# Orthonormal basis by a blocked QR on VectorE, skew matrix in four rounds, and a new order of work in three transformer layers

### What does this kernel compute?

```python
U, _ = jnp.linalg.qr(P)                      # P is 288 x 64, U the basis
v = jax.nn.silu(cond) @ W.T + b              # 2016 values for each sample
A = skew matrix 64 x 64 of v;  Rot = expm(A) # one for each of 16 samples
z = einsum('btn,nd->btd', x, U)
x = x + einsum('btd,nd->btn', z @ Rot - z, U)
for each of three layers:
    ada = silu(cond) @ W_ada + b_ada         # shift, scale and gate, 6 x 288
    x = x + gate_msa * attention(modulate(layernorm(x)))   # 16 heads of 18
    x = x + gate_mlp * mlp(modulate(layernorm(x)))         # 288 -> 1152 -> 288
```

### Which lines change?

The Gram matrix now lies in partitions 64 to 127 and the top of P in partitions 0 to 63 of the same tiles, and one VectorE operation works on both: the top lags one block of eight columns behind, so there are nine phases of eight columns. In a phase each partition holds the eight rows of the block and its own row, eight columns wide (`tiles`), so that no column needs TensorE. Between phases the block's combined transformation is applied to the whole matrices (`change_phase`, `spread_rows`). The skew matrix is made in four rounds of 1024 columns, each stored and loaded as it is ready; all but the first four samples of x, and the modulation weights behind them, are loaded after it. The power series needs one round of products fewer. The modulations of the layers are computed after the QR, among the final products. GpSimd does nothing of the series any more.

```diff
-SKEW_COLS = 512
-ROTATE_FROM, EXP_FROM, SQUARE_FROM = 18, 22, 34
-SKEW_AT, MOD_AT = (5, 12), (33, 40, 47)
+SKEW_COLS = 256
+WIDE = 8
+PHASES = R // WIDE + 1
+ROWS = WIDE + 1
...
+        SQUARES = {5: range(0, 6), 6: range(6, 15), 7: range(15, 24), 8: range(24, FILLS)}
+        PAIRS = {2: (0,), 4: (1, 2), 5: (3,), 6: (4,), 7: (5,), 8: (6,), PHASES: (7,)}
+        POWERS_AT, SERIES_AT = 3, 4
...
# sync
+                if n == 1:
+                    sp.wait_ge(s_skew_ps, 4)
+                    sp.wait_ge(s_a_ld, 16 * 8)
                 sp.dma_start(x_all[:, a:b, :, :], dram["x"][a:b].rearrange("s p t c -> p s t c")).then_inc(s_x[n], 16)
...
# tensor
+            def next_rows(k):
+                pe.wait_ge(s_spread, k + 1)
+                h = halves_of(k)
+                mm(chain_a[h, P:P + R], block_ones[h, h], spread[h, :, :].rearrange("p r c -> p (r c)"), start=True, stop=True,
+                   tile_position=(h.start, h.start)).then_inc(s_eight, 1)
+
+            def change_phase(k):
+                pe.wait_ge(s_whole, k + 1)
+                transposed_whole(k, chain_a).then_inc(s_whole_a, 1)
+                if k >= 1:
+                    pe.wait_ge(s_both, 2 * k)
+                transposed_whole(k, chain_b).then_inc(s_whole_b, 1)
+                next_rows(k + 1)
+                pe.wait_ge(s_whole_t, k + 1)
+                mm(chain_b[TOP, P + WIDE:P + BOTH], whole_t[TOP, TOP_COLS], both[TOP, TOP_COLS], start=True, stop=True,
+                   tile_position=(0, 0))
+                mm(chain_b[GRAM, P:2 * P], whole_t[GRAM, GRAM_COLS], both[GRAM, :], start=True, stop=True,
+                   tile_position=(R, R)).then_inc(s_both_ps, 1)
...
+            for k in range(PHASES):
+                if k == 0:
+                    skew(0)
+                if k == 1:
+                    skew(1)
+                    skew(2)
+                if k == 2:
+                    skew(3)
+                if k == POWERS_AT:
                     pe.wait_ge(s_a_neg, 1)
                     product(ps_a, a_neg, a_pos)
+                    pe.wait_ge(s_power, 1)
+                    product(ps_b, powers[:, :, 0, :], powers[:, :, 0, :])
+                if k == SERIES_AT:
+                    high_powers()
...
+                for i, f in enumerate(SQUARES.get(k, ())):
+                    square(f)
...
+                if k < LAST:
+                    change_phase(k)
...
+            for n in PAIRS[PHASES]:
+                transposed(2 * n + 1)
+                in_space(n)
+            modulation_rows(0)
             pe.wait_ge(s_c_t, 1)
...
                     for t in range(2):
                         difference(s, t)
+                if n in (0, 3):
+                    modulation_rows(1 + n // 3)
+                if n in (1, 4):
+                    modulation_columns(1 + n // 3)
...
# vector: one column
+            def sign_and_size(k, i):
+                n, h = WIDE * k + i, halves_of(k)
+                alpha = column_of(k, i)[h, i:i + 1]
+                dve.wait_ge(*((s_tile, k + 1) if i == 0 else (s_next, 7 * k + i)))
+                if (k, i) != (LAST, WIDE - 1):
+                    V.tensor_scalar(size[h, i % 2:i % 2 + 1], alpha, -1.0, alpha, ALU.mult, ALU.max).then_inc(s_size, 1)
+                V.tensor_scalar(sign[h, n:n + 1], alpha, 0.0, 0.5, ALU.is_ge, ALU.subtract).then_inc(s_sign, 1)
...
+                V.tensor_tensor(pivot[h, n:n + 1], size[h, i % 2:i % 2 + 1], norm[h, n:n + 1], ALU.add).then_inc(s_pivot, 1)
...
+                V.tensor_tensor(tile(k)[h, rows, cols], tile(k)[h, rows, cols], outer[h, rows, :], ALU.add).then_inc(s_update, 1)
...
+                V.scalar_tensor_tensor(out=turn[h, i % 2, rows], in0=column_of(k, i)[h, rows], scalar=sign[h, n:n + 1],
+                                       in1=norm_col[h, k % 2, rows, i], op0=ALU.mult, op1=ALU.add).then_inc(s_turn, 1)
...
+                V.reciprocal(recip[h, i % 2:i % 2 + 1], pivot[h, n:n + 1]).then_inc(s_recip, 1)
...
+                V.scalar_tensor_tensor(out=factor[h, rows, i], in0=turn[h, i % 2, rows], scalar=recip[h, i % 2:i % 2 + 1],
+                                       in1=mask[h, n, rows], op0=ALU.mult, op1=ALU.mult).then_inc(s_factor, 1)
+                dve.wait_ge(s_factor, n + 1)
...
+                V.scalar_tensor_tensor(out=current[h, (i + 1) % 2, rows], in0=factor[h, rows, i], scalar=tile(k)[h, i, i + 1:i + 2],
+                                       in1=tile(k)[h, rows, i + 1], op0=ALU.mult, op1=ALU.add).then_inc(s_next, 1)
...
+                V.tensor_tensor(outer[h, rows, :], factor[h, rows, i].unsqueeze(2).to_broadcast([width, n, WIDE]),
+                                tile(k)[h, i, i + 1:i + 1 + WIDE].unsqueeze(1).to_broadcast([width, n, WIDE]), ALU.mult).then_inc(s_outer, 1)
...
# layers: vector and gpsimd
-            def attention_stack(it):
...
             def attention_low(it):
+                pool.wait_ge(s_h_a, NCH * it + NCH)
                 pool.wait_ge(s_hhi_a, NCH * it + NCH)
                 low(h_att[1][:, :, :], h_full[:, 0:2, :], h_att[0][:, 0:2, :], s_hlo_a)
+                rows = slice(C - 2 * P, 2 * (C - 2 * P))
+                pool.wait_ge(s_hlo_a, it + 1)
+                low(h_att[0][rows, 2, :], h_full[rows, 2, :], h_att[0][rows, 2, :], s_hst_a)
+                pool.wait_ge(s_hst_a, it + 1)
...
+                if before:
+                    add_mlp(it - 1, 0)
                 if after_next:
                     attention_low(it + 2)
...
                 if before:
-                    add_mlp(it - 1)
+                    add_mlp(it - 1, 1)
...
# layers: scalar
+                if after:
+                    v_evict(it + 1, 0)
                 gather_sums(it)
...
-                if after:
-                    v_evict(it + 1, 0)
...
# layers: tensor
+                        if after and n == UP_USES - 1:
+                            score_unit(it + 1, 0)
                         up(m, n)
+                elif after:
+                    score_unit(it + 1, 0)
                 if after:
-                    score_unit(it + 1, 0)
                     score_unit(it + 1, 1)
```

More of the change, by code:

```diff
@@ L90, in rotation_setup @@
         p_nat = sb("p_nat", [KC, NCH, R])
-        lower = sb("lower", [R, 2, R])
-        pick = sb("pick", [R, R, R])
-        twin = sb("twin", [R, 2, R])
[L94 to L101, removed]
+        unit = sb("unit", [P, BOTH])
+        low = sb("low", [P, BOTH])
+        mask = sb("mask", [P, BOTH, ROWS])
+        eye = sb("eye", [P, WIDE * WIDE])
+        block_ones = sb("block_ones", [P, P])
+        both = sb("both", [P, 2 * R])
+        tiles = sb("tiles", [P, 2, ROWS, 2 * WIDE])
+        whole = sb("whole", [P, 2, BOTH])
+        current = sb("current", [P, 2, ROWS])
+        turn = sb("turn", [P, 2, ROWS])
+        factor = sb("factor", [P, ROWS, WIDE])
+        outer = sb("outer", [P, ROWS, WIDE])
+        norm_col = sb("norm_col", [P, 2, ROWS, WIDE])
+        spread = sb("spread", [P, WIDE, WIDE])
+        whole_t = sb("whole_t", [P, BOTH])
+        size = sb("size", [P, 2])
+        recip = sb("recip", [P, 2])
+        sign = sb("sign", [P, BOTH])
+        pivot = sb("pivot", [P, BOTH])
+        norm = sb("norm", [P, BOTH])
+        gram_norm = sb("gram_norm", [P, WIDE])
+        twin = sb("twin", [R, 2, R])
+        inv_norm = sb("inv_norm", [R, 2, R])
+        diag = sb("diag", [R, R])
         inv_beta = sb("inv_beta", [R, 1])
+        c_low = sb("c_low", [R, R])
         c_mat = sb("c_mat", [R, R])
@@ L151, in rotation_setup @@
         s_z = sem("s_z")
[L152 to L159, removed]
-        s_norm = sem("s_norm")
[L161 to L169, removed]
+        s_gram_ps = sem("s_gram_ps")
+        s_start = sem("s_start")
+        s_sign = sem("s_sign")
+        s_size = sem("s_size")
+        s_pivot = sem("s_pivot")
+        s_recip = sem("s_recip")
+        s_turn = sem("s_turn")
+        s_factor = sem("s_factor")
+        s_next = sem("s_next")
+        s_outer = sem("s_outer")
+        s_update = sem("s_update")
+        s_whole = sem("s_whole")
+        s_whole_a = sem("s_whole_a")
+        s_whole_b = sem("s_whole_b")
+        s_whole_t = sem("s_whole_t")
+        s_spread = sem("s_spread")
+        s_eight = sem("s_eight")
+        s_both_ps = sem("s_both_ps")
+        s_tile = sem("s_tile")
+        s_own = sem("s_own")
+        s_both = sem("s_both")
+        s_reset = sem("s_reset")
+        s_norm = sem("s_norm")
+        s_norm_col = sem("s_norm_col")
+        s_inv_norm = sem("s_inv_norm")
         s_diag = sem("s_diag")
+        s_c_low = sem("s_c_low")
         s_c_mat = sem("s_c_mat")
@@ L237, in _ @@
             G = nc.gpsimd
-            for r in range(2):
-                pool.wait_ge(s_v, r + 1)
+            G.memset(eye[:, :], 0.0).then_inc(s_eye, 1)
+            G.memset(mask[:, :, :], -2.0).then_inc(s_fixed, 1)
+            pool.wait_ge(s_eye, 1)
+            G.memset(eye[:, 0:WIDE * WIDE:WIDE + 1], 1.0).then_inc(s_eye, 1)
```

(222 more changed lines are left out.)

474 lines of the change are left out of this document (191 added, 283 removed).

### Where does the old version spend its time?

How to read it: one execution, slowest core, us unless ns; L and a number is a source line. 1 busy time by engine, 2 the same in 40 slices (tenths; PEclk the granted TensorE clock), 3 DMA queues, 4 the chain that set the end, 5 groups by cost and what they waited for, 6 DMA issues and landing times. The chain is left out here.

```text
span 2223.7 us, 50586 instructions
## 1 busy us (share of the span) xinstructions
PE 2029.8 (91%) x16725; PEld 1774.5 (80%) x16725; DVE 1307.9 (59%) x3082; ACT 1106.0 (50%) x1911; POOL 1006.7 (45%) x1008
## 2 busy tenths in 40 slices
PE   6597478999999998979999999998989999999996
PEld 2365267989888897769898988988878989898886
DVE  7487555655656566466565565656564656566551
ACT  2221154565564645544655556464446464655542
POOL 0200235545445454465454544544554545454544
PEclk9986589999999999999999999999999999999998
DMA  7402334233333333343333333333333332333320
GB/s 200 110 4 92 85 100 122 83 103 88 95 96 85 100 82 100 95 116 89 104 84 99 92 90 99 87 92 96 94 108 100 83 95 81 106 84 98 93 76 25
DMA packets 138576, 207.62 MB, mean 93 GB/s; under 512 B 34702, under 2 KB 94958, under 8 KB 138190
## 3 DMA queue, kind: packets, MB, share of 16 engines
q1 hardware_dynamic: 110478, 163.48, 26.9%
q10 hardware_dynamic: 24192, 27.94, 4.5%
q0 software_dynamic: 3808, 14.96, 2.4%
HBM read 99.74 MB, written 20.82 MB: 54 GB/s over the span
## 5 line engine op out<-in xcount | busy, mean ns | idle before, releaser
L1691 DVE TENSOR_REDUCE maxima<-scores 128x4 f32<-128x1024 f32 x384 | 457.0, 1222 | 170.9 <-PE scores L1441 167.3
L1024 POOL TENSOR_TENSOR hidden<-g_full,hidden 128x512 fp32r<-128x512 f32 (+1 forms) x240 | 282.5, 1187 | 327.9 <-ACT hidden L1261 326.1
L1503 PE MATMUL mlp_ps<-h_mlp,w_up 128*128 128x256 f32 (+1 forms) x3024 | 391.0, 285 | 32.8 <-ACT hidden L1261 21.7
L1218 ACT ACTIVATE probs<-scores 128x1024 f32<-128x1024 f32 x384 | 383.2, 1027 | 71.5 <-PE pv_ps L1478 45.8
L1503 PEld LDWEIGHTS mlp_ps<-h_mlp,w_up 128*128 128x128 f32 (+1 forms) x3024 | 368.0, 191 | 56.5 <-issue 27.8
L1358 PE MATMUL mlp_ps<-w_down,hidden 128*128 128x288 f32 x2592 | 391.4, 296 | 0.0
L1358 PEld LDWEIGHTS mlp_ps<-w_down,hidden 128*128 128x128 f32 x2592 | 372.8, 190 | 18.8
L1441 PE MATMUL scores<-k_stack,q_stack 108*128 108x512 f32 x768 | 238.7, 414 | 32.9 <-DVE maxima L1691 20.7
L1464 PE MATMUL scores<-q_stack,k_stack 110*128 110x256 f32 x1536 | 244.9, 292 | 4.4 <-ACT probs L1218 3.2
L1208 ACT ACTIVATE neg_max<-att_ps 16x256 fp32r<-16x256 f32 x48 | 17.9, 373 | 448.3 <-PE att_ps L1451 448.3
L1464 PEld LDWEIGHTS scores<-q_stack,k_stack 110*128 110x128 f32 x1536 | 206.0, 190 | 33.7 <-issue 19.7
(11 more groups left out here) (192 smaller groups left out, 3043.3 us busy)
## 6 DMA issues: line engine op xcount, KB each, us to landing
q_stack<-qk SPq DMA_DIRECT2D x144, 180.0 KB
k_stack<-qk SPq DMA_DIRECT2D x288, 90.0 KB
inv_sum<-inv_scratch ACTq DMA_DIRECT2D x192, 128.0 KB, 2.8
k_stack<-qk SPq DMA_DIRECT2D x288, 54.0 KB
x_in<-out_x SPq DMA_DIRECT2D x48, 288.0 KB, 3.8
x_mid<-out_x SPq DMA_DIRECT2D x48, 288.0 KB, 4.2
out_x<-x_out SPq DMA_DIRECT2D x48, 288.0 KB, 3.1
q_stack<-qk SPq DMA_DIRECT2D x144, 72.0 KB
```

What stands on the lines that cost most here:

```text
L1024: tt(out, full, high.bitcast(F32), ALU.subtract).then_inc(signal, 1)
L1218: evict(probs[:, u % 4, :, :, :], scores[u % 2][:, :, :, :], ACT.Exp, scale=SCALE)\
L1503: last = mm(up_bank[n % 2][:, (m % 2) * T:(m % 2 + 1) * T], w[:, m * P:(m + 1) * P], h, start=count == 0, stop=count == 6)
L1691: nc.vector.tensor_reduce(out=maxima[:, :, :, u], in_=scores[u % 2][:, :, :, :], axis=AX.X, op=ALU.max).then_inc(s_max, 1)
```

### How long did it take before?

| | |
|---|---|
| time, median of 3 runs | 2223.38 us (2221.36 to 2229.24) |
| the profiled execution: its own time, and its span | 2225.39 us, 2223.7 us |
| busy over the span: TensorE, VectorE, ScalarE, GpSimd | 91%, 59%, 50%, 45% |
| mean granted TensorE clock | 0.958 of full speed |
| VectorE reaches the matrix `c_mat` at the end of the QR | 192.5 us |
| first and last part of the rotated x from VectorE | 202.4 us, shortly before 219 us |

### Faster or slower?

Faster: a run takes 3.2% less time than it did.

| | before | after |
|---|---|---|
| time, median | 2225.56 us (4 runs) | 2155.66 us (4 runs, 2149.51 to 2158.17) |
| ratio | | 0.9682, 95% interval 0.9654 to 0.9711 |
| profiled execution: time, span | 2225.39, 2223.7 us | 2156.56, 2154.9 us |
| `c_mat`, end of the QR | 192.52 us | 136.06 us |
| first and last part of the rotated x | 202.38, 216.84 us | 153.92, 173.68 us |

The kernel is 69.9 us faster; the forecast was 34. In the spans, 42.4 us lie ahead of the layers' first operation (219.95 - 177.54) and 26.4 in the layers: from that operation to the end it is 2003.7 us before and 1977.4 after.

What follows compares the result with a forecast made beforehand. VectorE's QR chain was taken to bound the setup, TensorE the layers. The chain ending 44 us earlier, less 11 and 3 in the tail, left 30; with 4 in the layers, 2223.4 - 34 = 2189 us, range 2169 to 2209.

Steps and rivals of the forecast that it cites:

- 30 from the setup: Ahead of the layers: QR chain ends 44 us earlier, less 11 for modulations and about 3 for one more sample pair.
- the new order can touch only the changes of a layer: In the layers: TensorE is over 99% busy except at layer changes, so only those can gain, counted as 4 us.
- A new column of the QR: Setup, VectorE: 9 operations at 0.13 us each, 1.2 us a column; 71 columns take 85 to 90 us.
- the squarings and the series: Setup, QR chain: 32 squarings and ten series steps that fill in between columns add about 16 us.
- The eight changes from one block of columns to the next, with queueing: Setup, QR chain: two TensorE round trips per change, about 3.5 us each, 28 in all, plus some 7 of queueing.
- the queueing feared in the forecast: Setup, other-side case: TensorE work queued ahead costs 4 us per block change; with the hole back, 2243 us; slower given 0.03.
- The hole of 22.3 us: Setup, QR: VectorE's 22.30 us wait for the skew matrix should nearly go, as later loads leave it the queues.
- The tail: Between QR and layers: modulations moved there cost 11 us and one more pair of samples about 3.
- A chunk: Tail, modulations: three layers of three chunks, each priced at 0.79 plus 0.43 us, 11 us in all.

### Why the forecast came out at half the gain

The forecast was 34 us: 30 from the setup and 4 from the layers. Measured were 42 and 26, and the two parts were separated on the chip: with the old setup and the new layers the kernel took 2198.0 us, against 2222.5 for the kernel before and 2155.7 for the full change.

**The step that failed most: "the new order can touch only the changes of a layer".** It rested on TensorE being busy 99.11 of 100 us in the layers. The layers' 24 to 26 us come nearly all from exactly there: a steady half step went from 38.42 to 37.76 us, 38 times, which is 25 us; the nine others, around the changes of a layer, gave 3, about the 4 that were forecast. The cause is one small operation. The kernel before had VectorE subtract 32 rows of `h_att` between the sixth and the seventh of the half step's eight maxima; it took 1.24 us, of which 0.415 are its own and the rest goes with GpSimd's work at that time, the last maximum ended 0.84 us later for it, and TensorE, which transposes the maxima next, stopped. The change moved the subtraction to GpSimd. With that operation alone put back on VectorE the kernel took 2177.3 us, 22 more than with the full change, and the half step was 38.36 us again. Of the other edits in the layers, two were undone alone: with the eviction of V late again it took 2152.8 us and with the first score unit late again 2153.1, so neither is worth anything. The last one, GpSimd's addition of the MLP in two halves, was not undone alone; at most 4 us are left for it.

One reading would have shown it. The list of TensorE's waits before has the transposes of the maxima waiting for VectorE's last maximum, 11.9 us in 41 waits: one in nearly every half step, which I passed over since 0.3 us each looked small. And such a wait costs more than the idle column says: 0.24 us of idle time made the stretch 0.58 us longer, because the end of the products ahead and the start of those behind no longer overlap with anything. 41 times 0.58 is 24 us; 11.9 is only half of them. The Trainium skill, "TensorE: Matmul & The Clock Gate", section "Single matmul latency", puts the drain of one matmul, which comes on top of its streaming, at about 175 ns; the 0.16 and 0.18 us that the two sides of the stop cost here are of that size. "Perfetto Trace Analysis" in the Trainium skill warns at its head that matmul busy time is a bad metric for how close a kernel is to roofline; the trace here agrees, as a window with 99.11% busy still had 1.7% to gain.

**The setup: mechanism right, one term too large.** A new column of the QR was sized at 1.2 us (1.27 measured), the start at 6.5 us (7.05), the squarings and the series at 16 us in all. The eight changes from one block of columns to the next, with queueing, were put at 28 + 7 = 35 us, and the chain's end at 147 us. The end came at 134.6 us, and the block changes are the term that was off: from the end of a block to the next block's first operation they sum to 27.6 us, and that includes ten of the squaring and series operations counted elsewhere, about 4 us. An undisturbed change takes 1.8 to 2.2 us, not 3.5, partly because those operations run while TensorE has the data. The rest is five waits for `gram_norm`, a row of norms that ScalarE makes, 11.7 us, the longest 5.3. This is the queueing feared in the forecast, and mostly where it was feared: in the longest, TensorE came to the block change 4.5 us late, behind a projection of x (76.06 against 71.57), and ScalarE had the eviction of that projection ahead of the norm. No run moved these products away, so what the waits cost in the end is not shown.

**The hole of 22.3 us: right, and shown both ways.** In the kernel before, VectorE stood still for 22.3 us in the QR, since TensorE, which has the products of the QR behind those of the skew matrix in its program, itself waited 19.9 us for the matrix, and that came late through DRAM. I expected the hole nearly to go because x and the modulation weights leave the DMA queues to the skew matrix. Let go early in the new kernel, those loads made it 25 us slower (2181.0); held back in the kernel before, they made that one 17.8 us faster (2206.5 against 2224.3), and the wait for the last load of the matrix fell from 15.87 to 2.18 us. So 18 to 25 of the setup's 42 us belong to the order of the loads and not to the new QR.

**The tail: the sum right, partly by luck.** I charged 14 us for the modulations (11) and the last pair of samples (3) behind the QR. `c_mat`, the matrix at the end of the QR, came 56.5 us earlier and the layers 42.4, so the tail took 14.1 back. The terms were not so good. A chunk was priced at 0.79 + 0.43 us, but its two groups of matmuls overlap: at a granted clock of 1.00 three chunks took 2.6 us (154.31 to 156.94), not 3.7. Against that the first three ran at a granted clock of 0.50 and took 5.1 us (141.65 to 146.75), and the last pair 4.6 (137.08 to 141.65), at 0.62.

### What carries over to other kernels?

Where one engine is 99% busy, do not call the rest off the path: list its waits by count, and price one that comes back in every iteration at more than its idle time (here 0.58 us for 0.24). Small transfers that stand on the critical path should have the DMA engines to themselves; hold bulk loads until they have landed, as long as the bulk is not needed first. And undo edits one by one: of four edits in the layers one carried 22.7 of 26.4 us, and a wait that an edit visibly removed was worth nothing.

### What did the runs show of the hardware?

- The length of the subtraction on VectorE goes with what GpSimd does at the time. It has a shortest duration of 0.415 us and a median of 1.24 us, for the same 32 x 256 elements. VectorE's timeline of the kernel before, two of 48 occurrences, and then GpSimd's:

```profile
254.71 0.41 DVE L1662 TENSOR_TENSOR h_att<-h_full,h_att 32x256 fp32r<-32x256 f32 x1 [3.76 <-ACT h_att L1181]
669.78 1.24 DVE L1662 TENSOR_TENSOR h_att<-h_full,h_att 32x256 fp32r<-32x256 f32 x1
```

```profile
668.21 2.54 POOL L1024 TENSOR_TENSOR o_att<-o_full,o_att 128x512 fp32r<-128x512 f32 x2
```

  The first runs with no GpSimd arithmetic beside it, as one other does, and both take 0.415 us. The second starts while GpSimd's two subtractions on `o_att` run, to 670.75, and ends at 671.02, 0.27 us behind them. The other 46 of the 48, this one among them, all end 0.27 or 0.28 us behind the end of a GpSimd subtraction, whether they take 0.79 us or 1.54. The Trainium skill, "SBUF — State Buffer", section "SBUF: two separate sides", says that a VectorE operation with two SBUF inputs and a GpSimd operation that reads SBUF share an exclusive pair of ports, and that the later one blocks; the times here agree. At 0.415 us the subtraction would just fit into the 0.44 us that VectorE waits for scores at this place in the new kernel. So the estimate is that without GpSimd beside it TensorE would not have stopped; no run tried the operation there with GpSimd idle.
- In the tail TensorE runs at half clock (granted 0.50 from 140 to 150 us, the 1.2 GHz level) although it was busy for all of these 10 us, after a stretch, 134 to 140, in which it was busy for 3.48 of 6 us. Eight modulation matmuls that took 0.79 us in the kernel before, at a granted clock of 1.00, take 1.38 there.
